# A second TensorE pass, on the other half of the array's rows, beside each pass of attention's opening

## What was changed

A function `fill(r)` issues one more matmul, of head 0's keys against its queries on rows 0 to 47, into the bank `O`. It is called ahead of each of the three passes of `open_maxima`, and behind each of the two passes of the plain rounds 0 to 2: 23 x 3 + 3 x 2 = 75 passes. Each begins its own accumulation, no semaphore is tied to it, and nothing reads its result; the first pass that weighs values in the loop starts the bank anew.

```diff
--- before.py
+++ after.py
@@ -1267,12 +1267,20 @@
                     pe.wait_ge(opening_negated, 1)
                 if r - OPEN_FROM >= 2:
                     pe.wait_ge(opening_kept, r - OPEN_FROM - 1)
+                fill(r)
                 pe.matmul(ps[:, open_bank(r), :], q[h][rows, cols], k[h][rows, c * BLK:(c + 1) * BLK], start=True, stop=False)
+                fill(r)
                 pe.matmul(ps[:, open_bank(r), :], open_neg[:, cols], k[h][rows, (c + 1) * BLK:(c + 2) * BLK],
                           start=False, stop=True).then_inc(opening_scored, 1)
                 pe.wait_ge(max_reduced, r - MRING + 1)
+                fill(r)
                 pe.matmul(ps[:, M + 2 * (r % MRING) + 1, :], q[h][rows, cols], k[h][rows, (c + 1) * BLK:(c + 2) * BLK],
                           start=True, stop=True).then_inc(max_scored, 1)
+
+            def fill(r):
+
+                at = r % (SEQ // BLK) * BLK
+                pe.matmul(ps[:, O, :], k[0][0:KR, 0:P], q[0][0:KR, at:at + BLK], start=True, stop=True)
 
             def free(n):
 
```

## The program it belongs to

```python
def _L0_attn_ref(x, rope_cos, rope_sin, wq, wk, wv, wo, q_norm_w, k_norm_w):
    # HIDDEN = 128, HEADS = 16, HEAD_DIM = 8
    b, s, _ = x.shape
    q = (x @ wq.T).reshape(b, s, HEADS, HEAD_DIM)
    k = (x @ wk.T).reshape(b, s, HEADS, HEAD_DIM)
    v = (x @ wv.T).reshape(b, s, HEADS, HEAD_DIM)
    q = _rms_norm(q, q_norm_w)
    k = _rms_norm(k, k_norm_w)
    q = _apply_rope(q, rope_cos, rope_sin)
    k = _apply_rope(k, rope_cos, rope_sin)
    q = q / math.sqrt(HEAD_DIM)
    scores = jnp.einsum('bqhd,bkhd->bhqk', q, k)
    attn = jax.nn.softmax(scores.astype(jnp.float32), axis=-1)
    out = jnp.einsum('bhqk,bkhd->bqhd', attn, v).reshape(b, s, HIDDEN)
    return out @ wo.T
...
x = x + 0.5 * _L0_ffn_ref(_layernorm(x, axis=-1), ...)     # 8 experts, 2 a token, and a shared one
x = x + _L0_attn_ref(_layernorm(x, axis=-1), ...)          # x is 2 x 2048 x 128
x = x + 0.5 * _L0_ffn_ref(_layernorm(x, axis=-1), ...)
```

## Where the time went without the edit

| what | value |
|---|---|
| time, median of 3 | 1840.99 us |
| the profiled execution's own time | 1842.06 us |
| its span | 1840.3 us |
| busy TensorE, VectorE, ScalarE, GpSimd | 94%, 86%, 80%, 21% |
| mean granted TensorE clock, whole span | 0.974 |
| granted clock, 372 to 405 us | 0.50 |
| granted clock, 352 to 372 us; 415 to 435 us | 0.76; 1.00 |
| first pass of attention's opening starts | 365.28 us |
| first score of the full loop starts | 399.28 us |
| the loop's maximum reductions, starts at half clock | 404.72, 406.70, 408.68 us |
| ScalarE's Relu in the opening, mean | 597 ns |

### Its profile

One profiled execution on the slowest core, in us unless ns is written; L12 is line 12 of the kernel. 1 busy time (PEld: TensorE's weight loads), 2 busy tenths in 40 slices (PEclk: granted clock), 3 DMA queues, 4 the chain that ended last, 5 costly groups with the idle time before them and its releaser, 6 DMA issues. The chain is left out here.

```text
span 1840.3 us, 38408 instructions
## 1 busy us (share of the span) xinstructions
PE 1736.8 (94%) x14774; PEld 734.2 (40%) x14774; DVE 1590.1 (86%) x1973; ACT 1478.8 (80%) x2757; POOL 383.5 (21%) x561
## 2 busy tenths in 40 slices
PE   5699997799999999999999999999999999899998
PEld 3488775422222222222222222222222223477886
DVE  7466775769999999999999999999999999377665
ACT  3355564659999999999999999999999998656565
POOL 3366552300000000000000000000001000165665
PEclk9799998959999999999999999999999999999999
DMA  4454330410000000000000010000100100243442
GB/s 109 87 130 126 105 111 14 139 51 9 32 21 22 27 31 21 22 28 31 21 22 29 29 47 22 27 31 24 45 29 30 40 24 20 46 135 112 132 132 77
DMA packets 66611, 100.70 MB, mean 55 GB/s; under 512 B 12357, under 2 KB 34374, under 8 KB 65916
## 3 DMA queue, kind: packets, MB, share of 16 engines
q1 hardware_dynamic: 62177, 96.10, 18.2%
q10 hardware_dynamic: 4187, 2.12, 0.5%
q0 software_dynamic: 64, 0.04, 0.0%
HBM read 86.52 MB, written 11.30 MB: 53 GB/s over the span
## 5 line engine op out<-in xcount | busy, mean ns | idle before, releaser
L1202 ACT ACTIVATE at_prob<-ps 128x512 f32<-128x512 f32 x2048 | 1110.7, 596 | 61.4 <-PE ps L1298 41.0
L1348 DVE TENSOR_REDUCE at_mx<-ps 128x1 f32<-128x1024 f32 x1001 | 1140.9, 1212 | 11.3 <-PE ps L1255 11.3
L1310 PE MATMUL ps<-at_prob,vals 128*32 128x256 f32 x8192 | 656.0, 392 | 15.0 <-ACT at_sums L1207 15.0
L1298 PE MATMUL ps<-q_head,k_head 51*128 51x512 bf16 x2048 | 631.2, 383 | 5.4 <-ACT at_prob L1220 0.4
L1255 PE MATMUL ps<-k_head,q_head 48*128 48x512 bf16 x2002 | 618.0, 384 | 7.8 <-PEq L791 5.3
L1310 PEld LDWEIGHTS ps<-at_prob,vals 128*32 128x32 f32 x8192 | 162.7, 108 | 429.1 <-ACT at_prob L1202 402.6
L688 POOL TENSOR_TENSOR e_part<-e_silu,e_cw 128x512 f32<-128x512 f32 (+1 forms) x208 | 268.1, 1290 | 209.7 <-ACT e_silu L658 101.9
L1298 PEld LDWEIGHTS ps<-q_head,k_head 51*128 51x128 bf16 x2048 | 130.1, 93 | 437.5 <-ACT at_prob L1202 406.1
L701 DVE TENSOR_TENSOR ps<-e_part,ps 128x512 f32<-128x512 f32 (+1 forms) x208 | 144.5, 695 | 146.1 <-POOL e_part L688 143.7
L1130 POOL TENSOR_TENSOR at_mparts<-at_neg,at_zero 128x8 bf16<-128x8 f32 x64 | 12.8, 200 | 1100.6 <-DVE at_neg L1356 1100.6
L658 ACT ACTIVATE e_silu<-ps 128x512 f32<-128x512 f32 (+1 forms) x208 | 124.2, 597 | 126.0 <-PE ps L614 124.1
(11 more groups left out here) (282 smaller groups left out, 1256.0 us busy)
## 6 DMA issues: line engine op xcount, KB each, us to landing
e_cw<-comb_rows SPq DMA_DIRECT2D x80, 256.0 KB, 3.3
e_cw<-comb_rows SPq DMA_DIRECT2D x32, 224.0 KB, 3.1
e_cw<-comb_rows SPq DMA_DIRECT2D x32, 192.0 KB, 3.1
q_head<-q_rows SPq DMA_DIRECT2D x64, 96.0 KB
k_head<-k_rows SPq DMA_DIRECT2D x64, 96.0 KB
e_cw<-comb_rows SPq DMA_DIRECT2D x32, 160.0 KB, 2.9
e_cw<-comb_rows SPq DMA_DIRECT2D x48, 96.0 KB, 2.4
e_cw<-comb_rows SPq DMA_DIRECT2D x32, 128.0 KB, 3.1
```

What stands on the lines that cost most here:

```text
L1202: act.activation(prob[:, t % PROBS, c, :], ps[:, S + n % SRING, :], ACT.Exp).then_inc(exped, 1)
L1298: pe.matmul(ps[:, S + n % SRING, :], k[h % BUFS][0:KS, g * P:(g + 1) * P], q[h % BUFS][0:KS, at:at + BLK], start=True, stop=True).then_inc ...
L1310: done_one = pe.matmul(ps[32 * j:32 * j + 32, O, half * HALF_BLK:(half + 1) * HALF_BLK], vals[h % BUFS][:, g, :], prob[:, t % PROBS, j // ...
L1348: dve.tensor_reduce(mx[u % BUFS][:, j // 2, j % 2:j % 2 + 1], ps[:, at:at + 2, :].rearrange("p a t -> p (a t)"), AX.X, ALU.max).then_inc(m ...
```

## Expected

The prediction took TensorE's clock, at 0.50 (1.2 GHz) in the opening, as the bottleneck. Opening 8 us less, loop 4.7 us less, copy 1 us more: net 11.5 us less, 1829.5 us, range 1826 to 1842.

## On the chip

The edit hardly moved the run time (-0.34%).

The changed kernel took 1833.61 us (median of 13 runs, 1829.75 to 1837.11) against 1839.62 us for the kernel before (median of 13, 1836.49 to 1843.70). The ratio is 0.9966, 95% interval 0.9956 to 0.9975: about 6 us less, between 4.6 and 8.1. The forecast was 11.5 us less.

What follows compares the result with a forecast made beforehand.

Steps and rivals of the forecast that it cites:

- The added passes would be nearly free: In the opening: 75 added passes, started together with the real ones on opposite row halves, should cost next to nothing.
- Paired passes would raise the clock near 376 us: In the opening: paired passes from 365 us on look to the clock like the full loop's, lifting it near 376 us.
- The opening's rounds, 8 us: The other 17 of the opening's 26 rounds take about 0.80 us each: 17 x 0.48 = 8 us less.
- The copy of the first maxima may show by 1 us: At the opening's end: the copy, hidden under three slow rounds before, may show by 1 us.
- The loop's first eight rounds, 4.7 us: The full loop's first 8 rounds, 13.6 us before, take 8 x 1.11 = 8.9 us: 4.7 us less.
- The way to slower, passes one behind the other: Added passes run behind the real ones at low clock: 69 x 0.427 = 29 us more, 1870 us; slower 0.08.

## Looking back

### Why the prediction was right, and where its sum was too large

**The main cause.** The opening is the stretch ahead of attention's full loop in which TensorE, at half clock, makes the scores for the first maxima. The kernel is faster because TensorE's clock rises 10.9 us after the opening begins instead of 44.9 us after it. With the added passes on 33 rows of the array instead of 48, still side by side with the real ones, the clock stayed at 0.50 through the opening, the loop's first score came after 34.0 us as in the kernel before (28.1 us in the changed one), and the time was that of before, ratio 0.9994 (0.9984 to 1.0004). The change itself has 0.9966 (0.9956 to 0.9975). The forecast range, 1826 to 1842 us, held the time of the kernel before as well, so the steps below say more than the time.

**The added passes would be nearly free: right.** At half clock a round of three pairs takes 1.28 us, as three single passes did.

**Paired passes would raise the clock near 376 us, 10.7 us after the opening's start: right.** It rose 10.9 us after it, in the ninth of the 26 rounds. The forecast took this delay over from the full loop of the kernel before, and that it fitted within 0.2 us is in part luck: in the full loop the clock rose 6.7 us after the loop's start in the changed kernel, and 8.0 us after it with the added passes on 33 rows. That this is the rows that work and not the number of passes was an assumption, and held: pairs of 48 and 33 rows did not do it, pairs of 48 and 48 did. The Trainium skill, "TensorE: Matmul & The Clock Gate", section "What's actually happening", has the low clock as the default which activity releases. The rise agrees with that. But in the kernel before TensorE ran single 48-row passes without a gap for over 20 us and stayed at 0.50.

**The opening's rounds, 8 us: right.** Rounds at full clock take 0.79 us (forecast 0.80). The opening's last pass starts after 24.7 us instead of 33.0: 8.3 us.

**The copy of the first maxima may show by 1 us: too small.** This copy puts the first maxima in place before the loop's first score. It is made ready in round 22 and had three slow rounds to hide under. With the fast ones TensorE waits 2.98 us for it, and the opening's last pass is followed by the first score after 3.4 us instead of 1.0: 2.4 us are given back. What was overlooked is the queue that the copy stands in. Before the change it was empty, and the copy's packets moved 1.4 us after the issue. In the changed kernel the copy came while the loads of later heads were still moving, and its last packets moved 4.3 us after the issue; from the issue to the score it took 5.0 us. Making the maxima ready two rounds sooner took only 0.8 us off the wait, as the loads ended no sooner.

**The loop's first eight rounds, 4.7 us: the step that failed.** It took for granted that a clock once raised stays up. It fell at the end of the 2.98 us of waiting, as the loop began, and came back about 7 us into the loop, so the stretch from the first score to the eighth reduction took 11.75 us, against 13.54 before: 1.8 us. With the idle stretch filled by twelve passes on 128 rows the clock stayed at 1.00 and the same stretch took 9.7 us, which is 3.8 us less than before. The rest up to 4.7 is mostly a small error of the sum: eight rounds of 1.11 us, 8.9 us, leave out the 0.7 us from the first score to the first reduction. The Trainium skill, "TensorE: Matmul & The Clock Gate", section "HAM oscillation — how this bites in real kernels", tells of TensorE waiting for a DMA between bursts and starting the next one throttled. The trace agrees: 0.50 from the end of the wait on.

Together: 8.3 - 2.4 + 1.8 = 7.7 us in the traces, where 8 - 1 + 4.7 was forecast (11.7 us; the forecast itself said 11.5). The measured time fell by about 6 us, interval 4.6 to 8.1.

**The way to slower, passes one behind the other: not in this kernel, but real.** With the added passes on 8 rows they alternated with the real ones, and the kernel took 1887.31 us (ratio 1.0254), some 47 us more where 29 were named. That price had 69 passes of 0.427 us; there are 75, and added and real ones alike started 0.54 us apart.

### What to carry to other kernels

Where TensorE is busy all the time at half clock with passes on fewer than half of the rows, as here with 48, a second pass on the other half can bring the clock up for nothing, provided that both really start together; check this in the timeline, since it depends on the rows of both. Here such passes had to go on for as long as the clock was wanted: when they ended early, the clock fell again some 6 us later. And when a stretch gets faster, look for the chain that was hidden under it, here a small copy that now stands behind large loads in its queue. Its new wait cost twice: once as idle time, and again as the clock that fell at its end. Issuing such a copy sooner helps little while the loads ahead of it end when they did.

### What the runs showed of the hardware

- A pass on 8 rows does not overlap with one on 48 rows of the other half, while one on 33 rows does: starts 0.54 us apart in the first case, together in the second. The alternation costs more than single passes, 0.54 against 0.427 us at the same clock.
- TensorE's busy share says little of its clock: it was at 0.50 with pairs of 48 and 33 rows at 10.00 of 10.00 us busy, and rose with pairs of 48 and 48.
- At 1.00, single 48-row passes did not hold the clock: it fell 6 us after the last pair, with TensorE busy for three quarters of each microsecond or more.
- After an idle stretch of 2.98 us the clock fell as TensorE started again; after one of 2.14 us it fell too, 1.2 us after TensorE had started again. With the stretch filled by 128-row passes it stayed at 1.00.
- With pairs of 48 and 48 rows from the opening's start the clock rose after 10.8 to 11.3 us, in four runs.
- A 6 KB copy within SBUF moved its packets 1.4 us after its issue when no load stood ahead of it (three kernels), and its last ones 4.3 us after it when loads of 4 KB packets stood ahead in the queue.
